# The layers' rotary tables made three items later in GpSimd's list

## The chip, the cores and the metric

The kernel runs on the eight cores of one Trainium2 chip. Each core has five engines with an instruction list of its own: TensorE (PE), VectorE (DVE), ScalarE (ACT), GpSimd (POOL) and SyncE (SP), which issues the transfers. Engines wait for each other on semaphores only. Each core computes one of the eight sequences, with its own copy of all weights, and no core waits for another. The metric is the device time of the slowest core, in microseconds (us).

## The reference

A sequence of 512 tokens of width 128 goes through four blocks with a layer norm behind each: a memory filter over 40 taps, a local transformer of six layers, a gated recurrence, and a mixture of experts. The change lies in the six layers, which in short are:

```python
for i in range(6):
    x = attn_layer(shift_tokens(x), Wqkv[i], q_scale[i], k_scale[i], Wo[i]) + x
    x = ffn_layer(shift_tokens(x), ln_g[i], ln_b[i], W1[i], b1[i], W2[i], b2[i]) + x
# inside attn_layer, 16 heads of 64, windows of 32 tokens
q = l2norm(q) * qs
k = l2norm(k) * ksc
q = q * cos * scale + rotate_half(q) * sin * scale
k = k * cos * inv + rotate_half(k) * sin * inv
out = local_attention(q, k, v)
```

The kernel multiplies the rotary factors with `qs` and `ksc` once for each layer and each 128 tokens. This product is the table of which the change speaks.

## The kernel before

`stage_layers` cuts the sequence into 4 units of 128 tokens (`UNITS`). With 6 layers there are 24 items (`ITEMS`), item i being unit i mod 4 of layer i div 4; layers are counted from 0 here. Each engine's list is written by hand as a loop over steps. A call such as `rotate(s, 0, 1)` does part 0 of item s - 1; the last number is the lag. The numbers of steps are an engine's own: step 10 of GpSimd is not at the time of step 10 of VectorE. What counts is the order within each engine and the semaphores.

An item goes this way. TensorE projects q and k in four banks (L564), ScalarE squares them (L785), VectorE multiplies each bank with the table's cosines (`rotate`, L1078) and sines (L1084) and sums the squares (L1109). GpSimd takes the floor of the sums (`floors`, L942), their power -0.5 (`root`, L954), adds the two halves of the rotation (`add`, L962) and scales k by its norm (`norm`, L971). Then follow scores, exponentials, the weighing by the sums (`normalise`, L504, half on GpSimd), values and output. For the layer norm VectorE makes the variance (L1168), GpSimd its root (`ln_root`, L999) and VectorE the diagonal matrix with it (`diagonal`, L1175), from which TensorE spreads it (L698).

GpSimd's step s of before has, in this order: roots, adds, floors and norms of item s-5, the products of item s-6, `table_of(s, 0)` for item s (L934), the first floor of item s-4, and `ln_root` of item s-7. The table of the first unit of a layer waits for the layer's scale row:

```python
if u == 0:
    pool.wait_ge(scale_in, 16 * (l + 1))
need(pool, rot_sin, (i - 2 * UNITS + 1) * NQK)
pool.tensor_tensor(tab[...], table[:, u, :], scale[:, l % 2, :], ALU.mult).then_inc(tab_done, 1)
```

SyncE goes over the items too. At the first unit of layer l it issues `scales(l + 1)` (L521), which waits until the first table of layer l is made, and then the two transfers that mix neighbouring values (`vmix`, L548 and L549), which wait for the values of the item. At the last unit of layer l it issues the late weights of layer l + 1 (L526 to L529) behind them. So `scales(l + 1)` of layer l stands right behind the late weights of layer l. VectorE's `rotate` of bank 0 waits for the item's table; `next_weights` splits the next layer's weights in high and low parts (L1038) at the last unit of a layer.

## Time and profile before

| | |
|---|---|
| three runs, us | 994.64, 999.77, 999.22; median 999.22 |
| profiled execution, us | 1005.22 |
| its spans by core, us | 983.3 to 1003.4 |
| busy on core 3: PE, DVE, ACT, POOL | 839.0, 843.5, 661.7, 476.9 us |
| layers (items' tables) on core 3 | 46.8 to 462.3 us after the start |

The profile is of one execution. Its span runs from the first to the last instruction of a core; the time of the execution is a little longer. Busy shares are means over stages: GpSimd is busy nine tenths of the time in the layers and hardly at all in the recurrence behind them.

### The profile page before, as it was taken

Reading aid. Unit: us, or ns where it says so; the run is one execution under the profiler, and the core shown is the slowest. Engines: PE = TensorE matmul, PEld = TensorE weight load, DVE = VectorE, ACT = ScalarE, POOL = GpSimd, SP = SyncE. Lnnn points to the kernel's source line nnn. Section 1 sums busy time; section 2 is a strip of 40 time slices with the busy share of each in tenths; the row PEclk is TensorE's granted clock in tenths of the full one; section 3 lists DMA queues with packets and bytes.
Section 4 is the critical chain, followed back from the end, with each engine's and each line's share of the span. In section 5 each row is a group of like instructions: output and inputs, shape, how many; then the busy total and the mean of one; then the engine's idle time right before and its main releaser. Section 6 shows DMA issues by size and latency. Waiting matters only on the chain. (4 is left out here: it accounts for less than half of the span.)

```text
span 1003.4 us, 37604 instructions; the slowest of 8 cores (983.3 to 1003.4 us)
## 1 busy us (share of the span) xinstructions
PE 839.0 (84%) x14714; PEld 667.7 (67%) x14714; DVE 843.5 (84%) x3314; ACT 661.7 (66%) x2474; POOL 476.9 (48%) x480
## 2 busy tenths in 40 slices
PE   7356989998997999999999876888788777777686
PEld 3234768877785887788778765666666666666453
DVE  7276888897897889789989637999999999999775
ACT  1125888997996999799889853554554555555333
POOL 0279979987996988899889510000000000000102
PEclk9668999999998999999999985555555555555689
DMA  4213020311303032030221001000000000000000
GB/s 115 69 22 74 12 62 12 86 50 25 75 12 62 12 85 58 16 76 11 65 60 30 12 2 30 5 4 4 5 4 4 4 4 5 4 4 5 1 1 10
DMA packets 16544, 30.07 MB, mean 30 GB/s; under 512 B 4056, under 2 KB 7408, under 8 KB 16368
## 3 DMA queue, kind: packets, MB, share of 16 engines
q1 hardware_dynamic: 16368, 27.68, 11.3%
q8 instruction: 116, 1.90, 0.8%
q14 instruction: 60, 0.49, 0.2%
HBM read 21.12 MB, written 0.26 MB: 21 GB/s over the span
## 5 line engine op out<-in xcount | busy, mean ns | idle before, releaser
L1788 DVE TENSOR_SCALAR sb_rec_scaled_w<-sb_keep_lru_w,sb_rec_state 128x128 f32<-128x128 f32 x1024 | 247.0, 282 | 1.6
L821 ACT ACTIVATE sb_lay_prob<-ps_lay_bankS,sb_lay_nmax,sb_lay_rn 128x128 f32<-128x128 f32 x384 | 172.0, 476 | 5.4 <-DVE sb_lay_nmax L1127 5.0
L564 PE MATMUL ps_lay_bankA<-sb_keep_wqkv,sb_lay_xs 128*128 128x512 f32 x432 | 143.1, 443 | 27.9 <-DVE sb_keep_wqkv L1038 14.4
L954 POOL TENSOR_TENSOR sb_lay_rn<-sb_lay_floor,sb_keep_power 128x8 f32<-128x8 f32 x96 | 160.5, 1672 | 4.2
L1834 DVE TENSOR_TENSOR_SCAN sb_rec_state<-sb_rec_factor,sb_rec_state 128x2 f32<-128x2 f32 x1024 | 144.3, 161 | 13.6 <-ACT sb_rec_factor L1694 5.7
L962 POOL TENSOR_TENSOR sb_lay_rot<-sb_lay_rot,sb_lay_rotb 128x512 f32<-128x512 f32 x96 | 125.9, 1322 | 0.4 <-DVE sb_lay_rotb L1084 0.4
L564 PEld LDWEIGHTS ps_lay_bankA<-sb_keep_wqkv,sb_lay_xs 128*128 128x128 f32 x432 | 74.7, 200 | 42.1 <-issue 14.7
L1481 PE MATMUL ps_keep_a0even<-sb_rec_factor,sb_rec_scaled_w 128*32 128x1 f32 x2040 | 72.9, 202 | 29.1 <-ACT sb_rec_factor L1694 6.9
L1481 PE MATMUL ps_keep_a0odd<-sb_rec_factor,sb_rec_scaled_w 128*32 128x1 f32 x2048 | 73.1, 202 | 26.3 <-DVE sb_rec_scaled_w L1788 4.9
L1694 ACT ACTIVATE sb_rec_factor<-ps_keep_a0even 128x1 f32<-128x1 f32 x256 | 44.2, 173 | 75.1 <-PE ps_keep_a0even L1481 74.8
L1694 ACT ACTIVATE sb_rec_factor<-ps_keep_a0odd 128x1 f32<-128x1 f32 x256 | 44.2, 173 | 71.1 <-PE ps_keep_a0odd L1481 71.0
L1481 PEld LDWEIGHTS ps_keep_a0even<-sb_rec_factor,sb_rec_scaled_w 128*32 128x32 f32 x2040 | 51.9, 142 | 51.9 <-DVE sb_rec_scaled_w L1788 30.9
L821 ACT ACTIVATION_READ_ACCUMULATOR sb_lay_prob<-ps_lay_bankS,sb_lay_nmax,sb_lay_rn 128x1 f32 x384 | 85.3, 222 | 0.0
L1764 POOL TENSOR_TENSOR sb_rec_base<-sb_keep_x,sb_keep_xn 128x256 f32<-128x256 f32 x2 | 1.7, 838 | 175.2 <-DVE sb_rec_state L1834 175.2
L1481 PEld LDWEIGHTS ps_keep_a0odd<-sb_rec_factor,sb_rec_scaled_w 128*32 128x32 f32 x2048 | 52.1, 142 | 48.6 <-DVE sb_rec_scaled_w L1788 33.4
L176 POOL TENSOR_TENSOR sb_rec_in_rstd<-sb_rec_in_var,sb_keep_power 128x1 f32<-128x1 f32 x4 | 2.2, 545 | 160.3 <-DVE sb_rec_in_var L172 160.3
L1481 PE MATMUL ps_rec_a1odd<-sb_rec_factor,sb_rec_scaled_w 128*32 128x1 f32 x2048 | 72.3, 200 | 4.7 <-ACT sb_rec_factor L1694 4.4
L785 ACT ACTIVATE sb_lay_sq<-ps_lay_bankA 128x512 f32<-128x512 f32 x96 | 60.3, 629 | 22.8 <-PE ps_lay_bankA L564 22.8
L1078 DVE TENSOR_TENSOR sb_lay_rot<-ps_lay_bankA,sb_lay_tab 128x512 f32<-128x512 f32 x96 | 65.5, 682 | 11.0 <-ACT sb_lay_sq L785 5.4
L1481 PE MATMUL ps_rec_a1even<-sb_rec_factor,sb_rec_scaled_w 128*32 128x1 f32 x2040 | 72.2, 201 | 0.8 <-ACT sb_rec_factor L1694 0.5
L1084 DVE TENSOR_TENSOR sb_lay_rotb<-ps_lay_bankA,sb_lay_tab 128x256 f32<-128x256 f32 x192 | 71.5, 413 | 1.0 <-POOL sb_lay_rot L962 1.0
L1109 DVE TENSOR_REDUCE sb_lay_ss<-sb_lay_sq 128x8 f32<-128x512 f32 x96 | 64.8, 676 | 0.1
(351 smaller groups left out, 2195.5 us busy)
## 6 DMA issues: line engine op xcount, KB each, us to landing
sb_keep_wraw<-att_wqkv SPq DMA_DIRECT2D x36, 256.0 KB, 5.7
sb_lay_vmix<-sb_lay_vtok SPq DMA_DIRECT2D x48, 128.0 KB, 2.3
sb_lay_wo<-att_wo SPq DMA_DIRECT2D x6, 512.0 KB, 4.5
sb_lay_w<-ffn_w SPq DMA_DIRECT2D x6, 384.0 KB, 4.9
sb_keep_wraw<-moe_w SPq DMA_DIRECT2D x6, 256.0 KB, 5.4
sb_lay_w<-ffn_w SPq DMA_DIRECT2D x6, 192.0 KB, 5.2
sb_lay_scale<-att_scale SPq DMA_DIRECT2D x6, 128.0 KB, 6.0
sb_keep_lru_w<-lru_w SPq DMA_DIRECT2D x1, 576.0 KB, 6.4
```

The lines of the kernel that those rows point to most:

```text
L564: last = pe.matmul(bank[:, :], xs[a][:, i % 2, :], wqkv[c][:, j, :], start=(n == 0), stop=(n == 2))
L785: act.activation(sq[:, j % 2, :], bankA[j % 2][:, :], ACT.Square).then_inc(sq_done, 1)
L821: last = act.activation(prob[:, place, :], bankS[:, q % 2, k * P:(k + 1) * P], ACT.Exp, bias=nmax[:, place:place + 1], scale=rn[:, i % 2, ...
L954: pool.tensor_tensor(rn[:, i % 2, j, :], floor[:, i % 2, j, :], keep["power"][:, 0:1].broadcast_to([P, HB]), ALU.pow).then_inc(rn_done, 1)
L962: pool.tensor_tensor(rot[:, i % 2, j, :], rot[:, i % 2, j, :], rotb[:, j % 2, :], ALU.add).then_inc(added, 1)
L1078: dve.tensor_tensor(rot[:, i % 2, j, :].rearrange("p (h e) -> p h e", e=DH), part, cos, ALU.mult).then_inc(rot_cos, 1)
L1084: last = dve.tensor_tensor(rotb[:, j % 2, :].rearrange("p (h e) -> p h e", e=DH)[:, :, a:a + H2], part[:, :, c:c + H2], sin, ALU.mult)
L1109: dve.tensor_reduce(ss[:, i % 2, j, :], sq[:, j % 2, :].rearrange("p (h e) -> p h e", e=DH), AX.X, ALU.add).then_inc(ss_done, 1)
L1481: last = pe.matmul(out[m:m + COLS, :], weights[:, m:m + COLS], src, start=start, stop=stop, skip_group_check=True)
L1694: act.activation(factor[n][:, 1, t:t + 1], column(n, t), ACT.Sigmoid, scale=-1.0).then_inc(kept_scaled[n], 1)
L1788: dve.tensor_scalar(scaled_w[n][:, t % 2, :], w[:, W_HF[n], :], v[n][:, t:t + 1], None, ALU.mult).then_inc(kept_scaled[n], 1)
L1834: dve.tensor_tensor_scan(state[n][:, BEFORE:TO, t + 1], factor[n][:, :, t], state[n][:, V:TO + 1, t], 0.0, ALU.mult, ALU.add).then_inc(v_d ...
```

## The change

On all engines the lags in the layers become smaller by one, with the limits that hang on them (`LAST_LAG` 9 to 8, `GROUPS`). This alone leaves all orders as they were. `table_of` is the one call whose lag doesn't fall: it goes from 0 to 2. So the table of item i+3 gives its place to that of item i.

```diff
@@ GpSimd
             for s in steps():
-                if s == 6:
+                if s == 5:
                     b3_parts()
...
-                norm(s, 3, 5)
-                normalise(s, 2, 6)
-                normalise(s, 3, 6)
-                table_of(s, 0)
-                floors(s, 0, 4)
-                ln_root(s, 7)
+                norm(s, 3, 4)
+                normalise(s, 2, 5)
+                normalise(s, 3, 5)
+                table_of(s, 2)
+                floors(s, 0, 3)
+                ln_root(s, 6)
@@ VectorE
-                rotate(s, 0, 1)
-                squares(s, 0, 1)
-                maximum(s, 0, 2)
+                rotate(s, 0, 0)
+                squares(s, 0, 0)
+                maximum(s, 0, 1)
```

TensorE, VectorE, ScalarE and SyncE keep their lists to the word. On GpSimd three places show what moves. The first is the beginning of the layers, ahead of the first floor (L942) of item 0; `-` is before, `+` the change.

```order
 L1004 MEMSET sb_lay_vtok 128x1024
 L934 TENSOR_TENSOR sb_lay_tab<-sb_keep_table,sb_lay_scale 128x256 [waits lay_scale_in,keep_table_in]
-L934 TENSOR_TENSOR sb_lay_tab<-sb_keep_table,sb_lay_scale 128x256 x3
-L934 TENSOR_TENSOR sb_lay_tab<-sb_keep_table,sb_lay_scale 128x256 [waits lay_scale_in]
+L934 TENSOR_TENSOR sb_lay_tab<-sb_keep_table,sb_lay_scale 128x256
 L942 ISA
 L942 TENSOR_SCALAR sb_lay_floor<-sb_lay_ss 128x8 [waits lay_ss_done]
```

Five tables stood there and two stand there now; the wait for the scale row of layer 1 is no more among them.

The second is GpSimd's list around the first floor of item 12, ahead of the root (L999) of item 9. `sb_lay_tab` is the table, `lay_scale_in` the semaphore of the scale row. Before:

```order
L942 TENSOR_SCALAR sb_lay_floor<-sb_lay_ss 128x8 [waits lay_ss_done]
L954 TENSOR_TENSOR sb_lay_rn<-sb_lay_floor,sb_keep_power 128x8 [waits lay_k_scaled,lay_floor_done]
L971 TENSOR_TENSOR sb_lay_rot<-sb_lay_rot,sb_lay_rn 128x512 [waits lay_rn_done,lay_added]
L504 TENSOR_TENSOR sb_lay_prob<-sb_lay_prob,sb_lay_rsum 128x512 [waits lay_rsum_done] x2
L934 TENSOR_TENSOR sb_lay_tab<-sb_keep_table,sb_lay_scale 128x256 [waits lay_rot_sin,lay_scale_in]
L942 TENSOR_SCALAR sb_lay_floor<-sb_lay_ss 128x8 [waits lay_ss_done]
L999 TENSOR_TENSOR sb_lay_rstd<-sb_lay_var,sb_keep_power 128x1 [waits lay_var_done]
```

And now:

```order
L942 TENSOR_SCALAR sb_lay_floor<-sb_lay_ss 128x8 [waits lay_ss_done]
L954 TENSOR_TENSOR sb_lay_rn<-sb_lay_floor,sb_keep_power 128x8 [waits lay_k_scaled,lay_floor_done]
L971 TENSOR_TENSOR sb_lay_rot<-sb_lay_rot,sb_lay_rn 128x512 [waits lay_rn_done,lay_added]
L504 TENSOR_TENSOR sb_lay_prob<-sb_lay_prob,sb_lay_rsum 128x512 [waits lay_rsum_done] x2
L934 TENSOR_TENSOR sb_lay_tab<-sb_keep_table,sb_lay_scale 128x256 [waits lay_rot_sin]
L942 TENSOR_SCALAR sb_lay_floor<-sb_lay_ss 128x8 [waits lay_ss_done]
L999 TENSOR_TENSOR sb_lay_rstd<-sb_lay_var,sb_keep_power 128x1 [waits lay_var_done]
```

The table in this place was that of item 16, the first of layer 4, and waited for its scale row; it is now that of item 13, with no such wait. The same holds, some layers earlier or later, for the places ahead of the first floors of items 4, 8 and 16.

The third is the end of the layers, ahead of the first floor of item 20. Before:

```order
L971 TENSOR_TENSOR sb_lay_rot<-sb_lay_rot,sb_lay_rn 128x512 [waits lay_rn_done,lay_added]
L504 TENSOR_TENSOR sb_lay_prob<-sb_lay_prob,sb_lay_rsum 128x512 [waits lay_rsum_done] x2
L942 TENSOR_SCALAR sb_lay_floor<-sb_lay_ss 128x8 [waits lay_ss_done]
L999 TENSOR_TENSOR sb_lay_rstd<-sb_lay_var,sb_keep_power 128x1 [waits lay_var_done]
L954 TENSOR_TENSOR sb_lay_rn<-sb_lay_floor,sb_keep_power 128x8 [waits lay_exp_done,lay_floor_done]
```

And now:

```order
L971 TENSOR_TENSOR sb_lay_rot<-sb_lay_rot,sb_lay_rn 128x512 [waits lay_rn_done,lay_added]
L504 TENSOR_TENSOR sb_lay_prob<-sb_lay_prob,sb_lay_rsum 128x512 [waits lay_rsum_done] x2
L934 TENSOR_TENSOR sb_lay_tab<-sb_keep_table,sb_lay_scale 128x256 [waits lay_rot_sin]
L942 TENSOR_SCALAR sb_lay_floor<-sb_lay_ss 128x8 [waits lay_ss_done]
L999 TENSOR_TENSOR sb_lay_rstd<-sb_lay_var,sb_keep_power 128x1 [waits lay_var_done]
L954 TENSOR_TENSOR sb_lay_rn<-sb_lay_floor,sb_keep_power 128x8 [waits lay_exp_done,lay_floor_done]
```

There was no table here, since all 24 were made; now that of item 21 stands here, and those of items 22 and 23 ahead of the first floors of items 21 and 22.

## Rows read from the trace of the kernel before

**Rows 1.** Cores: span and mean granted clock of each core.

```profile
core 3: 1003.4 us, clock 0.792
core 4: 989.9 us, clock 0.794
```

**Rows 2.** Waits, core 3: total us, times, longest us.

```profile
POOL sb_lay_tab L934 <- DMA sb_lay_scale<-att_scale: 26.6, 6, 6.4
...
DVE sb_lay_diag L1175 <- POOL sb_lay_rstd L999: 23.0, 17, 5.5
...
PE ps_lay_bankW L698 <- DVE sb_lay_diag L1175: 14.5, 5, 4.9
```

**Rows 3.** GpSimd in order of time, start of layer 3 (start, us, idle before).

```profile
308.97 2.04 POOL L504 TENSOR_TENSOR sb_lay_prob<-sb_lay_prob,sb_lay_rsum 128x512 f32<-128x512 f32 x2 [0.74 <-DVE sb_lay_rsum L1135]
317.43 0.72 POOL L934 TENSOR_TENSOR sb_lay_tab<-sb_keep_table,sb_lay_scale 128x256 f32<-128x256 f32 x1 [6.42 <-DMA sb_lay_scale<-att_scale]
...
318.32 0.58 POOL L999 TENSOR_TENSOR sb_lay_rstd<-sb_lay_var,sb_keep_power 128x1 f32<-128x1 f32 x1
```

**Rows 4.** VectorE in order of time, the same stretch.

```profile
312.15 1.28 DVE L1038 TENSOR_TENSOR sb_keep_wqkv<-sb_keep_wraw,sb_keep_wqkv 128x512 fp32r<-128x512 f32 x2
318.94 0.28 DVE L1175 TENSOR_SCALAR sb_lay_diag<-sb_keep_ident,sb_lay_rstd 128x128 f32<-128x128 f32 x1 [5.50 <-POOL sb_lay_rstd L999]
```

**Rows 5.** SyncE's DMA issues in order of time, the same stretch.

```profile
307.44 0.57 SPq L526 DMA_DIRECT2D sb_lay_wo<-att_wo  x1
...
309.48 0.43 SPq L521 DMA_DIRECT2D sb_lay_scale<-att_scale  x1
```

**Rows 6.** TensorE in order of time, the same stretch.

```profile
319.27 0.79 PE L698 MATMUL ps_lay_bankW<-sb_lay_diag,sb_keep_ones 128*128 128x128 f32 x2 [4.92 <-DVE sb_lay_diag L1175]
```

**Rows 7.** Stretches, core 3: busy us of each engine, granted clock, DMA share.

```profile
319.00:338.00 19.00, 18.57 (x167) 15.03 (x168) 16.91 (x39) 13.02 (x34) 17.30 (x17) 0.88 0.07 16
338.00:358.00 20.00, 19.79 (x212) 16.23 (x210) 17.99 (x42) 18.21 (x54) 18.37 (x20) 1.00 0.25 60
```

**Rows 8.** The table's instructions, core 3: ns min/median/max, starts.

```profile
L934 POOL TENSOR_TENSOR sb_lay_tab<-sb_keep_table,sb_lay_scale x24: 722/726/3905, 46.8 to 462.3; 128x256 f32<-128x256 f32 x24
```

**Rows 9.** GpSimd and VectorE where item 20 comes in, core 3.

```profile
486.66 1.09 POOL L999 TENSOR_TENSOR sb_lay_rstd<-sb_lay_var,sb_keep_power 128x1 f32<-128x1 f32 x1 [1.61 <-DVE sb_lay_var L1168]
...
487.83 0.28 DVE L1175 TENSOR_SCALAR sb_lay_diag<-sb_keep_ident,sb_lay_rstd 128x128 f32<-128x128 f32 x1
```

**Rows 10.** GpSimd's root L999 of items 0, 16 and 20, core 3.

```profile
118.05 1.09 POOL L999 TENSOR_TENSOR sb_lay_rstd<-sb_lay_var,sb_keep_power 128x1 f32<-128x1 f32 x1 [0.27 <-DVE sb_lay_var L1168]
...
463.81 1.09 POOL L999 TENSOR_TENSOR sb_lay_rstd<-sb_lay_var,sb_keep_power 128x1 f32<-128x1 f32 x1 [0.55 <-DVE sb_lay_var L1168]
...
546.19 1.09 POOL L999 TENSOR_TENSOR sb_lay_rstd<-sb_lay_var,sb_keep_power 128x1 f32<-128x1 f32 x1 [1.03 <-DVE sb_lay_var L1168]
```

**Rows 11.** GpSimd and VectorE at the first items.

```profile
46.79 2.76 POOL L934 TENSOR_TENSOR sb_lay_tab<-sb_keep_table,sb_lay_scale 128x256 f32<-128x256 f32 x4 [3.25 <-DMA sb_lay_scale<-att_scale]
53.56 3.90 POOL L934 TENSOR_TENSOR sb_lay_tab<-sb_keep_table,sb_lay_scale 128x256 f32<-128x256 f32 x1 [4.01 <-DMA sb_lay_scale<-att_scale]
58.83 0.24 POOL L942 TENSOR_SCALAR sb_lay_floor<-sb_lay_ss 128x8 f32<-128x8 f32 x1 [1.36 <-DVE sb_lay_ss L1109]
...
53.19 3.69 DVE L1038 TENSOR_TENSOR sb_keep_wqkv<-sb_keep_wraw,sb_keep_wqkv 128x512 fp32r<-128x512 f32 x6
```

**Rows 12.** The same root, core 4.

```profile
116.89 1.09 POOL L999 TENSOR_TENSOR sb_lay_rstd<-sb_lay_var,sb_keep_power 128x1 f32<-128x1 f32 x1 [0.27 <-DVE sb_lay_var L1168]
...
450.38 1.09 POOL L999 TENSOR_TENSOR sb_lay_rstd<-sb_lay_var,sb_keep_power 128x1 f32<-128x1 f32 x1 [0.54 <-DVE sb_lay_var L1168]
...
532.65 1.09 POOL L999 TENSOR_TENSOR sb_lay_rstd<-sb_lay_var,sb_keep_power 128x1 f32<-128x1 f32 x1 [1.06 <-DVE sb_lay_var L1168]
```

**Rows 13.** GpSimd's table of item 9; VectorE's first rotation of item 6.

```profile
162.72 0.73 POOL L934 TENSOR_TENSOR sb_lay_tab<-sb_keep_table,sb_lay_scale 128x256 f32<-128x256 f32 x1
...
180.37 0.69 DVE L1078 TENSOR_TENSOR sb_lay_rot<-ps_lay_bankA,sb_lay_tab 128x512 f32<-128x512 f32 x1 [0.58 <-ACT sb_lay_sq L785]
```

More of the change, by code:

```diff
@@ L364, in stage_layers @@
     ITEMS = DEPTH * UNITS
-    LAST_LAG = 9
+    LAST_LAG = 8
     LAST = (WPB - 1) * WIN
@@ L759, in _ @@
                     entry.pe_deviation(pe, u)
-                scores(s, 0, 3)
-                turn_p(s, 1, 4)
-                turn_qk(s, 3, 3)
-                variance(s, 5)
-                project_qk(s, 2, 2)
-                u = entering(s, 6)
+                scores(s, 0, 2)
+                turn_p(s, 1, 3)
+                turn_qk(s, 3, 2)
+                variance(s, 4)
+                project_qk(s, 2, 1)
+                u = entering(s, 5)
                 if u is not None:
                     entry.pe_variance(pe, 2 * u)
-                turn_p(s, 2, 4)
-                values(s, 0, 4)
-                spread(s, 5)
-                turn_p(s, 3, 4)
-                u = entering(s, 6)
+                turn_p(s, 2, 3)
+                values(s, 0, 3)
+                spread(s, 4)
+                turn_p(s, 3, 3)
+                u = entering(s, 5)
                 if u is not None:
@@ L881, in _ @@
             for s in steps():
+                u = entering(s, 6)
+                if u is not None:
+                    entry.act_square_x(act, u)
+                copy_p(s, 3, 4)
+                gelu(s, 0, 5)
+                square(s, 3, 2)
+                gelu(s, 1, 5)
+                gelu(s, 2, 5)
+                next_weights(s, (2, 3), 2)
+                copy_o(s, 1, 4)
+                exponentials(s, 2, 3)
+                copy_qk(s, 0, 2)
+                copy_qk(s, 1, 2)
+                exponentials(s, 3, 3)
@@ L915, in _ @@
-                copy_p(s, 1, 4)
-                copy_qk(s, 3, 3)
-                exponentials(s, 0, 3)
-                exponentials(s, 1, 3)
-                copy_p(s, 2, 4)
-                square(s, 2, 2)
-                affine(s, 5)
-                copy_o(s, 0, 4)
+                next_weights(s, (0, 1), 1)
+                copy_p(s, 1, 3)
+                copy_qk(s, 3, 2)
+                exponentials(s, 0, 2)
+                exponentials(s, 1, 2)
+                copy_p(s, 2, 3)
+                square(s, 2, 1)
@@ L924, in _ @@
+                affine(s, 4)
+                copy_o(s, 0, 3)
         @block.gpsimd
@@ L1006, in _ @@
             for s in steps():
-                if s == 6:
+                if s == 5:
                     b3_parts()
-                u = entering(s, 9)
+                u = entering(s, 8)
                 if u is not None:
                     entry.pool_root(pool, 2 * u)
-                root(s, 0, 5)
-                add(s, 0, 5)
-                add(s, 1, 5)
-                u = entering(s, 9)
+                root(s, 0, 4)
+                add(s, 0, 4)
+                add(s, 1, 4)
+                u = entering(s, 8)
                 if u is not None:
                     entry.pool_root(pool, 2 * u + 1)
-                floors(s, 1, 5)
-                root(s, 1, 5)
-                floors(s, 2, 5)
-                add(s, 2, 5)
-                root(s, 2, 5)
-                norm(s, 2, 5)
-                add(s, 3, 5)
-                floors(s, 3, 5)
-                root(s, 3, 5)
-                norm(s, 3, 5)
-                normalise(s, 2, 6)
-                normalise(s, 3, 6)
-                table_of(s, 0)
-                floors(s, 0, 4)
-                ln_root(s, 7)
+                floors(s, 1, 4)
+                root(s, 1, 4)
+                floors(s, 2, 4)
+                add(s, 2, 4)
+                root(s, 2, 4)
+                norm(s, 2, 4)
+                add(s, 3, 4)
+                floors(s, 3, 4)
+                root(s, 3, 4)
+                norm(s, 3, 4)
[4 more added lines that the diff above has]
+                ln_root(s, 6)
         @block.vector
```

151 lines of the change are left out of this document (68 added, 83 removed).

## The prediction

> **What bounds the kernel now.** I read the spans of the cores first [rows 1]. The program shares nothing between cores, so its time is that of the slowest: core 3, 1003.4 us, in a profiled execution that took 1005.22 us as a whole. So 1.82 us lie around the span. Core 4 ends at 989.9 us, though all eight run the same list of instructions.
>
> Then the waits [rows 2]. Among them is one that needs no arithmetic to finish: GpSimd's rotary table waits 26.6 us in 6 places, at most 6.4 us, for the scale row that SyncE loads. The order of time at one of them shows what it holds up [rows 3 to 6]. GpSimd has finished its two products at 311.01 (308.97 plus 2.04). Its next instruction is the table of item 16, the first of layer 4, and it starts at 317.43, 6.42 us later. The scale row was issued at 309.48, behind the layer's late weights on the same queue [rows 5]; it is issued at that point because SyncE's list puts `scales(4)` behind the mixed values of item 11. Behind the table stands the layer norm's root of item 9 (317.43 table, 318.32 root) [rows 3]. VectorE ends its two splits at 313.43 (312.15 plus 1.28) and waits 5.50 us for that root before it scales the diagonal [rows 4]. TensorE then waits 4.92 us for the diagonal [rows 6]. All engines stop, so this wait lies on the path.
>
> TensorE pays once more behind it. In the stretch from 319 to 338 its granted clock is 0.88 and not the 1.00 of the next one [rows 7], so for a while it ran at the lower of its two levels, 1.2 and not 2.4 GHz, after it had been idle for 4.92 us.
>
> **The change, part by part.** All engines lose one step of lag but the table's lag rises from 0 to 2, so only the table moves against the rest: that of item i goes to where that of item i+3 stood. Nothing moves on TensorE, VectorE, ScalarE or SyncE, and the number of tables stays 24, of 0.726 us each in the median [rows 8].
>
> *1. The four waits inside the pipeline go.* The first tables of layers 2 to 5 (items 8, 12, 16, 20) now stand three items, some 60 us, behind the point where they stood, and a scale row lands within 8 us of its issue (309.48 to 317.43 in [rows 3, 5]). The wait at this table becomes zero. What that is worth I do not take from the waits but from a part of this kernel that lacks them. The last layer's successor has no table: in the stretch where item 20 comes in, GpSimd goes without a table. There it waits 1.61 us for the variance, and the diagonal of VectorE starts without any wait [rows 9]. All else in that step is as in the other layer starts: six blocks of the next weights are split there too. So the period of four items from the root of item 16 to that of item 20 is my model of a layer without the wait. On core 3 it is 546.19 - 463.81 = 82.38 us, and the four periods before it took 463.81 - 118.05 = 345.76 us [rows 10]. 345.76 - 4 x 82.38 = **16.2 us** saved on core 3. The slow stretches of TensorE behind the waits are in this sum, since they lie in the same periods.
>
> The other bounds for this term: VectorE's waits for the root sum to 23.0 us in 17 places [rows 2], of which a part (those of the ordinary steps) stays; and the scale waits without the first two (3.25 and 4.01, [rows 11]) are 26.6 - 3.25 - 4.01 = 19.3 us. 16.2 is below both, since a layer start has its own later waits. The same sum on core 4: periods of 450.38 - 116.89 = 333.49 against 4 x (532.65 - 450.38) = 329.08, so only 4.4 us [rows 12]. Its transfers landed sooner. Hence the cores come together: core 3 ends at 1003.4 - 16.2 = 987.2, core 4 at 989.9 - 4.4 = 985.5. Core 3 stays the slowest, so the gain counts in full in the profiled execution: 1005.2 - 16.2 = 989.0.
>
> *2. The start.* Before, five tables are made ahead of the first floor, the fifth after a wait of 4.01 us and taking 3.90 us instead of 0.73, beside VectorE's six splits (53.19 to 56.88). GpSimd still waits 1.36 us for the first sum of squares at 58.83 behind it [rows 11]. So taking the three tables and the wait away gives nothing here, unless the splits were held by the table: 3.69 us for six is 0.62 each, and the split pair at [rows 4] takes 1.28 for two, 0.64 each. I take zero; the bounds are 0 and 0.1 us.
>
> *3. The three tables at the end.* Items 21 to 23 now have theirs ahead of the floors of items 20, 21 and 22, where there was none. That is 3 x 0.73 = 2.2 us if nothing covers them. At the first of the three GpSimd waits 1.61 us for the variance [rows 9], more than a table, so it costs nothing; at the next two I expect the same, as GpSimd waits 0.55 us for the same variance behind a table at item 16 and 1.03 without one at item 20 [rows 10]. Zero taken, bounds 0 and 2.2 us.
>
> *4. Is the table still in time?* This is what speaks against the change, so I looked for the smallest distance. The table of item 6 now stands where item 9's stood, ending at 162.72 + 0.73 = 163.45; VectorE's first rotation of item 6 starts at 180.37 [rows 13]: 16.9 us to spare, and that cover is three times the largest wait removed. SyncE's `scales(4)` waits for the count of the table of item 12. This now stands ahead of the floor of item 11, a whole item before the issue at 309.48 [rows 5], so that some 20 us (a quarter of 82.38) remain. The buffer of a table is free once the rotations of item i-8 are over, far behind. Cost zero.
>
> A word on the neighbour. One table took 3905 ns where the median is 726 [rows 8], beside the splits [rows 11]. The Trainium skill ("SBUF — State Buffer", Who interferes with whom) says that a GpSimd instruction and a VectorE one with two SBUF inputs take one shared port pair in turn, the second to issue being blocked whole. By that rule the three tables at new places could be held too. If each were held as that one was, 3 x (3.9 - 0.73) = 9.5 us would be lost, and the time would be 994.5. The trace agrees with the rule for that one table, but its median says that at the places which the tables keep they have their plain length, so I give no chance of its own to a hold.
>
> **From the profiled execution to the runs.** The median of the runs shown, 999.22 us, is 6.0 below the profiled 1005.22. If the 6.0 lies outside the scale waits, the gain is the whole 16.2 and the time 983.0. If it all lies in them (the waits are of transfers, which differ most between cores), only 10.2 is left to gain and the time is 989.0. The root of item 0 starts at 118.05 on core 3 and 116.89 on core 4 [rows 10, 12], so the start, too, varies; the layers without wait hardly do (82.38 and 82.27). I take nearly the middle, leaning to the first: 14.2 us, **985.0 us**.
>
> **The rivals.**
> - *The waits are shorter in unprofiled runs*, as on core 4: 4.4 us saved, 999.2 - 4.4 = 994.8, just within the 0.5% (5.0 us) that a measurement of this kernel can tell from no change. For it: core 4 runs the same program. Against it: were the waits that short, the slowest core would end near core 4's 989.9, not at 999.22 - 1.82 = 997.4. Chance 0.05.
> - *Another wait takes the place of the removed one at a layer start.* The split pair keeps VectorE busy until 313.43, and values and exponentials go on beside it; of the 5.50 us only a part would come through. If half of the 16.2 did, 999.2 - 8.1 = 991.1. Against it stands the start of item 20, which is that case in the flesh, with no wait ahead of the diagonal [rows 9]. Chance 0.08.
> - *The table comes too late (the other side).* At its new place it stands behind the norms of item i-2 and the products of item i-3. If GpSimd were more than 16.9 us later against VectorE than in [rows 13], the first rotation would wait in every one of 23 items; each microsecond beyond adds 23 us, and 0.3 us beyond with no gain left would give 999.2 + 7 = 1006. It decides only when the distance is gone, and GpSimd gets earlier by the change. Chance 0.02.
> - *Nothing moves at all*: the wait goes but the end is set elsewhere. The stop of all engines at 313 to 319 excludes it nearly. Chance 0.01.
> - The forecast, 983 to 989: 0.84.
>
> **How the numbers follow.** The range takes in both ends of the step from profile to runs, 983.0 and 989.0, below them 3 to 4 us for cores whose plain layers or starts are shorter, above them 2.2 us for uncovered tables: 979.5 to 991. It leaves out the first, third and fourth rival, and part of the second. Faster by over 0.5%: 0.84 + 0.08 = 0.92. Within 0.5%: 0.05 + 0.01 = 0.06. Slower: 0.02.
>
> **What the profile of the changed kernel would show.** GpSimd's waits of the table for the scale row fall from 26.6 us in 6 places to about 3.3 in one, the first. VectorE's longest wait for the root, 5.50 us, falls below 1 us. TensorE's wait of 4.92 us for the diagonal is gone and its clock reads 1.00 in the layers. Every period of four items is within 1.5 us of 82.38, and the spans of cores 3 and 4, 13.5 us apart before, come within 5 us of each other. Step 3 is right if the period of items 16 to 20 stays within 0.5 us of 82.38; step 4 if no rotation waits for GpSimd's table. A new wait of more than 1 us at the diagonal, or periods of 84 us, would prove me wrong; so would runs whose slowest core hardly waited for scale rows before.

## The result, and the profile after

| | before | changed |
|---|---|---|
| runs shown, us | 994.64, 999.22, 999.77, 1021.24; median 999.5, without the last 999.22 | 984.84, 986.77, 987.37, 988.32; median 987.07 |
| ratio | | 0.9893 [0.9862, 0.9924] |
| profiled execution, us | 1005.22 | 988.32 |
| its spans by core, us | 983.3 to 1003.4 | 977.2 to 986.5 |

The kernel became faster by 1.1% [0.8, 1.4], 10.7 us by the ratio. Two later measurements of the same kernel beside other experiments gave 0.9916 [0.989, 0.9941] and 0.9917 [0.9878, 0.9955], about 8.3 us. (The ratios, and the means of spans further down, leave out disturbed runs such as that of 1021.24 us; the medians of the experiments are over all runs.) The forecast was 985.0 us in a range of 979.5 to 991.0; the median lies 2.1 us above it and inside the range.

The spans of the cores come first, as before [rows 1]. Core 3, which ended last before, is now the first to end; core 5 is the slowest.

```profile
core 3: 977.2 us, clock 0.795
core 4: 980.8 us, clock 0.794
core 5: 986.5 us, clock 0.794
```

The waits of core 5, in total us, times and longest us, answer to [rows 2]. The table's wait is down to one place, the first row of all. VectorE's wait for the root is 7.4 us in 13 places with 0.7 the longest, where it was 23.0 in 17 with 5.5. TensorE's for the diagonal is 1.2 us in one place, where it was 14.5 in five.

```profile
DVE sb_lay_diag L1175 <- POOL sb_lay_rstd L999: 7.4, 13, 0.7
...
POOL sb_lay_tab L934 <- DMA sb_lay_scale<-att_scale: 3.8, 1, 3.8
```

The place of [rows 3 and 4], the start of layer 3, on the same core 3 in order of time: GpSimd, then VectorE. The table follows the two products at once, and the root of item 9 comes 1.22 us behind the table's start; it waits only for VectorE's variance. The diagonal starts without a wait, where it waited 5.50 us.

```profile
295.60 2.04 POOL L504 TENSOR_TENSOR sb_lay_prob<-sb_lay_prob,sb_lay_rsum 128x512 f32<-128x512 f32 x2 [0.74 <-DVE sb_lay_rsum L1135]
297.59 0.73 POOL L934 TENSOR_TENSOR sb_lay_tab<-sb_keep_table,sb_lay_scale 128x256 f32<-128x256 f32 x1
...
298.81 1.09 POOL L999 TENSOR_TENSOR sb_lay_rstd<-sb_lay_var,sb_keep_power 128x1 f32<-128x1 f32 x1 [0.28 <-DVE sb_lay_var L1168]
```

```profile
298.78 1.29 DVE L1038 TENSOR_TENSOR sb_keep_wqkv<-sb_keep_wraw,sb_keep_wqkv 128x512 fp32r<-128x512 f32 x2
299.98 0.28 DVE L1175 TENSOR_SCALAR sb_lay_diag<-sb_keep_ident,sb_lay_rstd 128x128 f32<-128x128 f32 x1
```

The stretches of core 3 around it, with the busy time of each engine and the granted clock behind the parentheses, answer to [rows 7]. The first lies right behind the diagonal, as the stretch of 0.88 did before; its clock is 1.00, and so is that of the next.

```profile
300.00:318.00 18.00, 17.84 (x200) 15.08 (x197) 16.90 (x40) 16.80 (x49) 17.55 (x16) 1.00 0.08 17
319.00:338.00 19.00, 18.43 (x203) 15.17 (x201) 17.39 (x39) 17.20 (x52) 17.81 (x18) 1.00 0.28 80
```

The table's own instructions (ns min, median, max) on core 3 answer to [rows 8]: the one of 3905 ns is gone, and none of the 24 is longer than 735 ns, at the new places at the end of the layers neither.

```profile
L934 POOL TENSOR_TENSOR sb_lay_tab<-sb_keep_table,sb_lay_scale x24: 716/727/735, 43.6 to 499.7; 128x256 f32<-128x256 f32 x24
```

Last, the roots of items 0, 16 and 20 on core 5, now the slowest, against [rows 10].

```profile
117.02 1.09 POOL L999 TENSOR_TENSOR sb_lay_rstd<-sb_lay_var,sb_keep_power 128x1 f32<-128x1 f32 x1 [0.27 <-DVE sb_lay_var L1168]
```

```profile
447.49 1.09 POOL L999 TENSOR_TENSOR sb_lay_rstd<-sb_lay_var,sb_keep_power 128x1 f32<-128x1 f32 x1 [0.55 <-DVE sb_lay_var L1168]
...
529.87 1.09 POOL L999 TENSOR_TENSOR sb_lay_rstd<-sb_lay_var,sb_keep_power 128x1 f32<-128x1 f32 x1 [1.04 <-DVE sb_lay_var L1168]
```

So on the core that sets the end, the four periods from the root of item 0 to that of item 16 took 447.49 - 117.02 = 330.47 us, against 345.76 before: 15.3 us less. The fifth took 82.38, as before. The start gave 118.05 - 117.02 = 1.0, the rest behind item 20 gave 0.6 (457.2 before, 456.6 now). That is all of the 16.9 us between the two profiled executions, though it compares two cores: core 3 itself became 26.2 us faster and core 5 3.2 us slower (983.3 before), 5.2 of which is its start (root of item 0 at 111.78 before).

### The profile page after: what moved, and what is told of

Read it like the earlier page. It is cut to its first block and busy times, and to the rows that moved or that the text cites. A ratio compares the mean times of both kernels' runs of the same rounds, so it can differ in the third digit from the quotient of the medians.

```text
span 986.5 us, 37604 instructions; the slowest of 8 cores (977.2 to 986.5 us)
## 1 busy us (share of the span) xinstructions
PE 834.7 (85%) x14714; PEld 665.2 (67%) x14714; DVE 842.7 (85%) x3314; ACT 661.3 (67%) x2474; POOL 476.6 (48%) x480
## 5 line engine op out<-in xcount | busy, mean ns | idle before, releaser
L1078 DVE TENSOR_TENSOR sb_lay_rot<-ps_lay_bankA,sb_lay_tab 128x512 f32<-128x512 f32 x96 | 65.3, 681 | 11.8 <-ACT sb_lay_sq L785 10.7
L785 ACT ACTIVATE sb_lay_sq<-ps_lay_bankA 128x512 f32<-128x512 f32 x96 | 60.5, 632 | 22.0 <-PE ps_lay_bankA L564 21.9
L1116 DVE TENSOR_REDUCE sb_lay_smax<-ps_lay_bankS 128x8 f32<-128x1024 f32 x48 | 58.3, 1215 | 8.9 <-PE ps_lay_bankS L643 7.6
```

The costliest lines, as they stand in the source:

```text
L785: act.activation(sq[:, j % 2, :], bankA[j % 2][:, :], ACT.Square).then_inc(sq_done, 1)
L1078: dve.tensor_tensor(rot[:, i % 2, j, :].rearrange("p (h e) -> p h e", e=DH), part, cos, ALU.mult).then_inc(rot_cos, 1)
L1116: dve.tensor_reduce(smax[:, g * 2 * HQ:(g + 1) * 2 * HQ], bankS[:, :, :].rearrange("p b (h e) -> p (b h) e", e=P), AX.X, ALU.max, negate=T ...
```

## The experiments

Three questions were open. Is the removed wait for the scale row all of the gain, or do the tables' new places (no third table beside VectorE's splits at the start, three more at the end) have a share? What made the row late: its place in SyncE's list, or the late weights ahead of it? And why do some layer starts of the changed kernel still take longer than others? Line numbers in rows of some of these kernels are up to 2 higher than in the kernel printed above.

**The table stays, the row comes early.** Before, with the scale row of layer l + 2 issued at the last item of layer l, ahead of its mixed values.

```diff
-                need(sp, tab_done, (l - 1) * UNITS + 1)
+                need(sp, tab_done, max((l - 1) * UNITS, min(l, 1)))
...
-                if u == 0 and l + 1 < DEPTH:
-                    scales(l + 1)
+                if i == 0:
+                    scales(1)
+                if u == UNITS - 1 and l + 2 < DEPTH:
+                    scales(l + 2)
```

> The kernel before with only SyncE's list changed: the scale row of layers 2 to 5 is issued one item earlier, ahead of the mixed values of the last unit of the layer two before, and GpSimd's list stays that of before (tables three items ahead, five at the start, none in the last three items). Theory A (all of the gain is the four waits of GpSimd's table for its scale row): the wait of the table for the row falls from 26.6 us in 6 places to the first two (7 to 8 us), the periods of four items fall to 81.4 to 82.4 us on every core, or up to 2.5 us more where a layer start is a slow one, and the ratio to before is that of the change, 0.986 to 0.992. Theory B (the place of the table in GpSimd's list is what counts, as the fewer tables at the start or the tables at the end): the ratio is 0.997 to 1.003, or lies between the two by the share of the place.

Measured: 988.73 us, ratio 0.9907 [0.987, 0.9944]. On every core the table waits for a row in two places only, those of items 0 and 4, for 4.0 to 8.2 us in all. Core 0:

```profile
POOL sb_lay_tab L936 <- DMA sb_lay_scale<-att_scale: 7.2, 2, 4.1
```

No table was moved, and the time is that of the change. So the four waits are the gain.

**Only four tables move, by one item.** Before, with the tables of items 8, 12, 16 and 20 made one item later and all others where they stood.

```diff
-                table_of(s, 0)
+                first = lambda i: i >= 2 * UNITS and i % UNITS == 0
+                if first(s - 1):
+                    table_of(s, 1)
+                if not first(s):
+                    table_of(s, 0)
```

> The kernel before, with only the first tables of layers 2 to 5 (items 8, 12, 16, 20) made one item later; all 20 other tables stand where they stood before. Theory A: one item is about 20 us and a scale row lands within 8 us of its issue, so the four waits are gone and the ratio is that of the change, 0.986 to 0.992, with periods of 81.4 to 82.4 us. Theory B (three items are needed, or the other 20 tables matter): waits of some us remain at these tables, or the ratio stays above 0.995.

Measured: 990.31 us, ratio 0.9913 [0.9883, 0.9942]. Core 3 waits as in the kernel before this one:

```profile
POOL sb_lay_tab L934 <- DMA sb_lay_scale<-att_scale: 5.1, 2, 3.1
```

One item of distance is enough, and the other twenty tables need not move.

**The changed kernel again**, on the chip of these two.

> The changed kernel itself, beside the others on the same chip, for comparison. Both theories: ratio to before 0.986 to 0.992. It also shows again how much cores differ at their layer starts: 22.0 us from root to root where VectorE's copy of the attended tokens takes 0.47 us for its two halves, 22.9 or 24.4 where it takes 1.37.

Measured: 990.02 us, ratio 0.9916 [0.989, 0.9941]. The two ways to the same end and the change itself are within 1.6 us of each other. What the three tables at the start do beside the splits, and the three at the end, is worth nothing that can be measured.

**The wait put back, first try.** The changed kernel, with each scale row issued three items later, so that it stands as close ahead of its table as before.

```diff
-                if u == 0 and l + 1 < DEPTH:
+                if i == 0:
+                    scales(1)
+                if i >= UNITS and u == UNITS - 1 and l + 1 < DEPTH:
                     scales(l + 1)
```

> The changed kernel with only SyncE's list changed: the scale rows of layers 2 to 5 are issued three items later, right behind the mixed values of the item whose successor's first floor stands behind the table in GpSimd's list. So the wait is put back at the table's new place. Theory A: GpSimd's table waits again in four places, 2 to 6 us each (a little less than before, since no late weights stand ahead of the row in the queue there), VectorE waits at the diagonal behind it, and the time is 5 to 14 us above the changed kernel, a ratio to before of 0.993 to 1.002. Theory B: the time stays within 2 us of the changed kernel, 0.987 to 0.991.

Measured: 989.86 us, ratio 0.9913 [0.988, 0.9947]. The wait did not come back, which was not expected. Core 3, first SyncE's issue, then GpSimd's table:

```profile
194.03 0.56 SPq L521 DMA_DIRECT2D sb_lay_scale<-att_scale  x1
```

```profile
198.38 0.73 POOL L936 TENSOR_TENSOR sb_lay_tab<-sb_keep_table,sb_lay_scale 128x256 f32<-128x256 f32 x1
```

From issue to table 4.35 us pass, and the row is there. In [rows 3, 5] 7.95 us passed. These are two places; over the four rows of layers 2 to 5 on all eight cores a row lands 3.1 to 4.9 us behind its issue here (mean 3.6), and 3.6 to 7.9 before (mean 5.4). The longest wait for one of these rows on any core is 0.6 us (core 4). The difference between the two places is that the late weights do not stand ahead of the row here. As a test of the wait it decides nothing; as a hint it led to the next two.

**The wait put back with the weights.** The changed kernel, with the late weights and behind them the scale row at the third unit of a layer. This restores what stood ahead of the row as well.

```diff
-                if u == 0 and l + 1 < DEPTH:
-                    scales(l + 1)
+                if i == 0:
+                    scales(1)
...
-                if u == UNITS - 1 and l + 1 < DEPTH:
+                if u == UNITS - 2 and l + 1 < DEPTH:
                     late_weights(l + 1)
+                    if l:
+                        scales(l + 1)
```

> The changed kernel with SyncE's list changed: from layer 1 on the late weights of the next layer and, right behind them, the scale row of the layer after are issued behind the mixed values of a layer's third item. So the row again has four larger transfers ahead of it, and the first floor behind its table in GpSimd's list is that of the next item, as in the kernel before. Theory A (the waits cost the time, and they are made by the transfers ahead of the row): GpSimd's table waits in four places for the row, 1.5 to 6 us each, and the ratio to before is 0.993 to 1.002. Theory B (the changed order itself gives the gain): the ratio stays at that of the change, 0.987 to 0.992, with or without the waits.

Measured: 1001.48 us, ratio 1.0017 [0.9998, 1.0036]. Here is the whole gain lost with all tables at their new places. The row stands at the same point of SyncE's list as in the first try, behind the mixed values of the third item; only the four late weights have come between. They cost it 2.07 us of issuing (below) and about 1.1 us in landing (3.6 to 6.5 us, mean 4.7, against a mean of 3.6 there). Core 2, the slowest: its waits, SyncE's list from the first late weight to the row, and GpSimd.

```profile
POOL sb_lay_tab L936 <- DMA sb_lay_scale<-att_scale: 16.6, 5, 4.3
DVE sb_lay_diag L1177 <- POOL sb_lay_rstd L1001: 16.0, 17, 3.1
...
PE ps_lay_bankW L700 <- DVE sb_lay_diag L1177: 7.3, 5, 2.5
```

```profile
279.26 0.58 SPq L526 DMA_DIRECT2D sb_lay_wo<-att_wo  x1
...
281.33 0.43 SPq L521 DMA_DIRECT2D sb_lay_scale<-att_scale  x1
```

```profile
287.91 0.72 POOL L936 TENSOR_TENSOR sb_lay_tab<-sb_keep_table,sb_lay_scale 128x256 f32<-128x256 f32 x1 [4.26 <-DMA sb_lay_scale<-att_scale]
```

The chain is that of [rows 3 to 6] again: table, root, diagonal, TensorE. From the root of item 0 to that of item 20 this core takes 425.8 us, 13.0 more than core 5 of the change (412.9); its waits for scale rows sum to 16.6, of which 3.6 belong to the first row. The sum of the waits is not the whole account of a core, though: from item 0 to item 20 core 0 takes 415.1 us with waits of 7.7, but core 1 takes 423.2 with 8.9.

**The control: only the weights move.**

```diff
-                if u == UNITS - 1 and l + 1 < DEPTH:
+                if u == UNITS - 2 and l + 1 < DEPTH:
                     late_weights(l + 1)
```

> The control for the run that put the wait back: the changed kernel with the late weights issued behind the mixed values of a layer's third item, as there, but with the scale rows where the change has them, so that no table waits for one. Theory A (the row's wait is what cost that run its gain): the ratio to before is near that of the change, 0.987 to 0.994, and the periods of four items are 81.4 to 83 us. Rival (moving the weights itself cost it, since in that run the last period, which has no row, was up to 83.3 us too): the ratio is 0.996 or above, with no wait for a row in the trace.

Measured: 990.82 us, ratio 0.9898 [0.9862, 0.9934]; the changed kernel beside it, below, 992.17. So the loss of the experiment before is not that of the weights' place. The expected periods were missed: they go up to 84.0 us, the longest with starts of 24.3 and 24.4 us, which the changed kernel has too. The waits on core 2:

```profile
DVE sb_lay_diag L1175 <- POOL sb_lay_rstd L999: 7.4, 13, 0.8
...
POOL sb_lay_tab L934 <- DMA sb_lay_scale<-att_scale: 3.5, 1, 3.5
```

> The changed kernel once more beside the control, for a comparison on the same chip: ratio to before 0.987 to 0.994.

Measured: 992.17 us, ratio 0.9917 [0.9878, 0.9955].

**The row ahead of the weights.** Before, with all tables in place and the row at nearly the old time, but ahead of the four late transfers instead of behind them.

```diff
-                if u == 0 and l + 1 < DEPTH:
-                    scales(l + 1)
+                if i == 0:
+                    scales(1)
...
                 if u == UNITS - 1 and l + 1 < DEPTH:
+                    if l + 2 < DEPTH:
+                        scales(l + 2)
                     late_weights(l + 1)
```

> The kernel before with one swap in SyncE's list: the scale row of layers 2 to 5 is issued ahead of the four late weights instead of behind them, some 2 us sooner and with nothing large before it. GpSimd's list is that of before. Theory C (it is the transfers ahead of the row in its queue that make the wait, not the short distance): the row lands within 4.4 us of its issue, GpSimd's table waits at most 1 us for it, nothing waits at the diagonal beyond 0.8 us, and the ratio is that of the change, 0.987 to 0.993. Theory D (the distance is what is too short): waits of 2 us and more remain, ratio 0.995 or above.

Measured: 993.58 us, ratio 0.9944 [0.9923, 0.9966]: about half of the gain. All six waits are still there, but shorter. Core 2, SyncE and GpSimd at a layer start:

```profile
POOL sb_lay_tab L936 <- DMA sb_lay_scale<-att_scale: 10.4, 6, 3.1
```

```profile
218.13 1.61 SPq L521 DMA_DIRECT2D sb_lay_scale<-att_scale  x1
219.79 0.43 SPq L526 DMA_DIRECT2D sb_lay_wo<-att_wo  x1
```

```profile
220.52 2.04 POOL L504 TENSOR_TENSOR sb_lay_prob<-sb_lay_prob,sb_lay_rsum 128x512 f32<-128x512 f32 x2 [1.00 <-DVE sb_lay_rsum L1137]
224.10 0.74 POOL L936 TENSOR_TENSOR sb_lay_tab<-sb_keep_table,sb_lay_scale 128x256 f32<-128x256 f32 x1 [1.54 <-DMA sb_lay_scale<-att_scale]
```

The table starts 5.97 us behind the row's issue, having waited 1.54, and the longest wait of the diagonal on this core is 0.8 (on core 4 it is 1.5). Neither theory came out whole. Over the four rows on eight cores a row lands 4.7 to 6.4 us behind its issue, mean 5.3, never within the 4.4 of theory C, and hardly sooner than before (mean 5.4): what the swap gained is the 2 us by which the row is issued earlier. So both were at work: the row was issued late, and it took long, with heavy transfers around it on either side, where without them it landed within 4.9. The change removes the first and makes the second harmless.

**How far may a table move?** The changed kernel with all tables one item later still.

```diff
-                table_of(s, 2)
+                table_of(s, 3)
```

> The changed kernel with all tables one item later still, four items behind the place of before, right ahead of the first floor of their own item. By the rows of before the table of item 6 would end at 182.85 us, where the first rotation of item 6 starts at 180.37, and behind the table stands the same item's floor. Theory A (the distance left by the change is 17 us, and one item of 20 us more uses it up): VectorE waits for GpSimd's table at the first rotation of nearly every item, 2 to 4 us, and the time is 40 to 90 us above the change, a ratio of 1.03 to 1.08. Rival (tables are ready early enough anywhere): the ratio stays below 1.0.

Measured: 1042.99 us, ratio 1.044 [1.0402, 1.0479]. The list of waits names the table in 19 places of VectorE's rotation, and in four more a matmul that was long done. On core 3 the rotation starts 0.03 us behind the end of its table in all items but the first. Core 3: these waits, and one place on GpSimd and VectorE.

```profile
DVE sb_lay_rot L1078 <- POOL sb_lay_tab L934: 60.5, 19, 7.9
...
DVE sb_lay_rot L1078 <- PE ps_keep_a0odd L594: 12.4, 4, 3.1
```

```profile
189.47 0.72 POOL L934 TENSOR_TENSOR sb_lay_tab<-sb_keep_table,sb_lay_scale 128x256 f32<-128x256 f32 x1
```

```profile
190.22 0.69 DVE L1078 TENSOR_TENSOR sb_lay_rot<-ps_lay_bankA,sb_lay_tab 128x512 f32<-128x512 f32 x1 [3.08 <-PE ps_keep_a0odd L594]
```

The table ends at 190.19 and the rotation starts at 190.22. (This is one of the four that are put down to the matmul.) The edge of prediction step 4 is real and one item away: an item takes 81.4 / 4 = 20.3 us, the distance was 16.9, so 3.4 us are missing each time, and the waits are (60.5 + 12.4) / 23 = 3.2. The price is 43 us over the kernel before and 52 to 55 over the change (by the ratios), since it is paid in almost every item.

**The slower starts.** In the changed kernel the time from the root of a layer's first item to the next root takes one of three values, over 8 cores and 5 starts: 22.0 us (30 times), 22.85 (6) or 24.4 (4). In all 40 the value goes with one pair of VectorE's copies (L1152, the attended tokens in two halves). Core 5 in one of 24.4, VectorE, GpSimd and TensorE:

```profile
133.71 1.37 DVE L1152 COPY sb_lay_xs<-sb_lay_xa 64x128 f32<-64x128 f32 x2
...
140.08 1.22 DVE L1116 TENSOR_REDUCE sb_lay_smax<-ps_lay_bankS 128x8 f32<-128x1024 f32 x1 [2.16 <-PE ps_lay_bankS L643]
```

```profile
133.95 1.04 POOL L971 TENSOR_TENSOR sb_lay_rot<-sb_lay_rot,sb_lay_rn 128x512 f32<-128x512 f32 x1
```

```profile
135.13 0.49 PE L684 MATMUL ps_lay_bankW<-sb_lay_xs,sb_keep_mean 128*128 128x128 f32 x2 [0.75 <-DVE sb_lay_xs L1152]
...
137.38 2.06 PE L632 MATMUL ps_lay_bankS<-sb_lay_kT,sb_lay_qT 64*128 64x128 f32 x16
```

And core 3 at the same place, in one of 22.0:

```profile
130.69 0.47 DVE L1152 COPY sb_lay_xs<-sb_lay_xa 64x128 f32<-64x128 f32 x2
...
134.66 1.21 DVE L1116 TENSOR_REDUCE sb_lay_smax<-ps_lay_bankS 128x8 f32<-128x1024 f32 x1
```

```profile
130.94 1.13 POOL L971 TENSOR_TENSOR sb_lay_rot<-sb_lay_rot,sb_lay_rn 128x512 f32<-128x512 f32 x1
```

```profile
131.22 0.49 PE L684 MATMUL ps_lay_bankW<-sb_lay_xs,sb_keep_mean 128*128 128x128 f32 x2
...
132.79 1.16 PE L632 MATMUL ps_lay_bankS<-sb_lay_kT,sb_lay_qT 64*128 64x128 f32 x16
```

GpSimd's norm (L971) starts 0.24 or 0.25 us behind the pair in both. On core 5 the norm takes 1.04 and the pair 1.37, ending as the norm ends; on core 3 the norm takes 1.13 and the pair 0.47. It is so in all 40 starts of this kernel: a pair of 0.47 goes with a norm of 1.12 or 1.13, a pair of 1.37 with one of 1.04. So one of the two is held each time. The second copy of the pair and the norm start within 0.01 us of each other on both cores, so the rows don't tell which was first. The Trainium skill ("SBUF — State Buffer", Who interferes with whom) states this: the shared port pair goes to whoever issues first, for its whole instruction, and a copy can want it. By that rule one of the two is always held, and the trace agrees, with 0.09 us on the one side and 0.9 on the other.

On core 5 TensorE then idles 0.75 us ahead of the mean (L684), 1.07 us having gone just before. In the 4 us behind, its granted clock is 0.59, on core 3 it is 1.00; the rows are stretches as above.

```profile
136.00:140.00 4.00, 4.00 (x39) 2.44 (x37) 1.92 (x5) 1.34 (x4) 2.92 (x4) 0.59 0.67 240
```

```profile
133.00:137.00 4.00, 4.00 (x54) 3.38 (x54) 4.00 (x9) 3.04 (x10) 3.72 (x5) 1.00 0.71 256
```

The score products (L632) take 2.06 us there against 1.16 on core 3, and VectorE waits 2.16 us for them. In the starts of 22.85 the same two idles are there, but the clock holds (1.00 from 219 to 223 us on core 5) and this wait is 0.57.

To test it, the mean goes behind the projection on TensorE, where the held copy is no longer waited for:

```diff
                     entry.pe_candidate(pe, u)
-                mean(s, 4)
                 project_qk(s, 1, 1)
+                mean(s, 4)
                 u = entering(s, 5)
```

> The changed kernel with one swap in TensorE's list: the mean of the attended tokens stands behind the projection of q's second bank instead of ahead of it. Theory E (a layer start of 22.9 or 24.4 us instead of 22.0 comes from VectorE's copies of the attended tokens taking 1.37 instead of 0.47 us, for which TensorE waits 0.75 us more at the mean, and in some places so that its clock falls): TensorE has 0.95 us of other work for that time, the starts of 24.4 us are gone and those of 22.9 shrink to below 22.3, and the time is 1 to 4 us below the change (0.9985 to 0.996 of it). Rival (the held copy delays VectorE itself, TensorE's wait is a symptom): starts of 22.9 us remain and the time stays within 1 us of the change.

Measured: 985.5 us, ratio 0.9872 [0.9836, 0.9908]. Core 3 in a start with a held pair:

```profile
128.76 1.37 DVE L1152 COPY sb_lay_xs<-sb_lay_xa 64x128 f32<-64x128 f32 x2
...
132.89 1.21 DVE L1116 TENSOR_REDUCE sb_lay_smax<-ps_lay_bankS 128x8 f32<-128x1024 f32 x1
```

```profile
128.46 1.66 PE L564 MATMUL ps_lay_bankA<-sb_keep_wqkv,sb_lay_xs 128*128 128x512 f32 x6 [1.12 <-DVE sb_lay_xs L1062]
130.18 0.49 PE L684 MATMUL ps_lay_bankW<-sb_lay_xs,sb_keep_mean 128*128 128x128 f32 x2
```

The copy is held as before, but no idle stands ahead of the mean, and `smax` (L1116) starts without a wait. Of 25 starts with a held pair 24 now take 22.2 us instead of 22.85 or 24.4. (Fourteen take 22.0. The two left take 23.0; they are on cores 0 and 1, whose mean clock is 0.782 and 0.781 in this execution, where cores 4 to 7 read 0.795 to 0.800.) The mechanism is shown by these rows. The time alone wouldn't have shown it: the intervals of the change and of this kernel overlap.

**The start of the layers.** TensorE waits 13.66 us for the first split weights there, and VectorE 7.17 us for a vector of the recurrence (`lru_vec`), which stands ahead of the splits in its list though nothing needs it so early. Core 5 of the change:

```profile
51.99 0.48 DVE L1211 TENSOR_SCALAR sb_keep_bias<-sb_keep_ident,sb_keep_lru_vec 128x128 f32<-128x128 f32 x2 [7.17 <-DMA sb_keep_lru_vec<-lru_vec]
```

```profile
53.40 2.90 PE L564 MATMUL ps_lay_bankA<-sb_keep_wqkv,sb_lay_xs 128*128 128x512 f32 x6 [13.66 <-DVE sb_keep_wqkv L1038]
```

The edit puts these products into step 3 of VectorE's loop.

```diff
-            dve.wait_ge(keep["lru_in"], 32)
-            lru_vec = keep["lru_vec"]
...
             for s in steps():
+                if s == 3:
+                    dve.wait_ge(keep["lru_in"], 32)
+                    lru_vec = keep["lru_vec"]
...
                 rotate(s, 2, 1)
```

> The changed kernel with VectorE's list changed at the start of the layers: the small products with the recurrence's vectors, which wait for their own transfer (7.2 us of idle time on core 5 of the changed kernel, until 51.99 us), stand no more ahead of the six splits of the first weights but in the loop's fourth step. Theory F (this wait holds up TensorE's first projection, which waits 13.7 us for the splits, and so moves everything behind it): the root of item 0 starts 5 to 7 us earlier on every core, 107 to 113 us instead of 112 to 118.5, the periods behind stay, and the time is 4 to 7.5 us below the change, a ratio to before of 0.980 to 0.988. Rival (the first table's scale row or another transfer, landing at 47.5 us, ends the start next): the root of item 0 moves by less than 2 us.

Measured: 980.66 us, ratio 0.9812 [0.9777, 0.9847]. The root of item 0 comes at 108.4 to 111.5 us on the eight cores, after 112.2 to 118.5 in the change.

> The changed kernel with both edits: the splits of the first weights ahead of the recurrence's vectors, and the mean behind the projection of q's second bank. If the two are independent, the ratio to before is 0.976 to 0.985 (5 to 7 us at the start and 1 to 4 us at the layer starts below the change), all starts of layers take 22.0 to 22.3 us, and it beats every kernel of this study.

With both edits: 978.03 us, ratio 0.9779 [0.974, 0.9818], and spans of 972.8 to 976.0 us. This beats both kernels: by 22 us the one before, by 11 to 14 the changed one (0.9779 against 0.9893 and 0.9917, measured on other occasions). All 40 starts take 22.0 to 22.2 us. Core 3 at the beginning, VectorE, TensorE and GpSimd:

```profile
44.56 4.77 DVE L1038 TENSOR_TENSOR sb_keep_wqkv<-sb_keep_wraw,sb_keep_wqkv 128x512 fp32r<-128x512 f32 x6
```

```profile
45.39 2.90 PE L564 MATMUL ps_lay_bankA<-sb_keep_wqkv,sb_lay_xs 128*128 128x512 f32 x6 [5.83 <-DVE sb_keep_wqkv L1038]
```

```profile
46.25 1.92 POOL L934 TENSOR_TENSOR sb_lay_tab<-sb_keep_table,sb_lay_scale 128x256 f32<-128x256 f32 x2 [2.77 <-DMA sb_lay_scale<-att_scale]
```

The splits start 8 us earlier than on core 5 above and TensorE's wait falls from 13.66 to 5.83. Six splits now take 4.77 us and not 3.69, since GpSimd's two tables fall beside them: two of the splits take 1.22 instead of 0.68 each, and the two tables 1.92 where two plain ones take 1.45.

## Why the prediction was right, and where it missed

The mechanism was right: faster by over 0.5%, by the waits for the scale row.

- *What bounds the kernel.* Right. The row's wait removed without touching a table gives the same time, and put back it takes the gain away again with all tables at their new places.
- *Step 1, 16.2 us in the profiled execution.* 16.9 was measured, 15.3 of it in the four periods, but between core 3 before and core 5 now. On core 3 itself, of which the sum was made, the four periods fell by 19.9 us (345.76 to 325.84). The plain period of item 20 was a good model, but not quite the plain one: on core 3 it held a slower start (22.85 us), and a period without one is 81.4. On other cores it was met twice over, as 83.9 with a start of 24.4. The two errors nearly cancel for the slowest core, which is luck: 330.47 us on core 5 against 4 x 82.38 = 329.52.
- *The cores come together.* Right: cores 3 and 4 are 3.6 us apart after 13.5. That core 3 stays the slowest was wrong. At 977.2 us it is the fastest, since all its starts are of the 22.0 kind and its layers began at 114.00. Core 5 ends at 986.5, where 987.2 was said of core 3; that these are so near is luck as well.
- *Step 2, the start: zero.* Right within the spread. The root of item 0 lies between 112.2 and 118.5 us over the cores, where it was 111.8 to 118.6. From one execution to the other a single core moved more than that: core 3 started 4.05 us earlier, core 5 5.24 later.
- *Step 3, three tables at the end: zero.* Right. Core 5's fifth period is 82.38 as core 3's was, both with a held pair, and where item 20 comes in GpSimd's wait for the variance falls from 1.61 us on core 3 to 0.95 on core 5: the table stands in what was idle time. The bound of "within 0.5 us of 82.38" failed on core 3 (81.38), on the good side and for the reason of the starts. Core 5, GpSimd:

```profile
470.33 1.09 POOL L999 TENSOR_TENSOR sb_lay_rstd<-sb_lay_var,sb_keep_power 128x1 f32<-128x1 f32 x1 [0.95 <-DVE sb_lay_var L1168]
```

- *Step 4, in time.* Right: no rotation waits. For item 6 the distance on core 3 is 16.8 us, where 16.9 was said; the smallest behind item 0, which has no item ahead of it, is that of item 3, 15.6. One item further, it is gone in all items but the first.
- *The hold of the three tables by the neighbour.* Right to give it no chance: the longest table is 740 ns on core 5. The rule itself was at work elsewhere, at the copies.
- *Periods within 1.5 us of 82.38, and the clock at 1.00 in the layers.* Missed in two of the forty: 83.89 (core 1) and 83.97 (core 5), both with a start of 24.4. That is next to the 84 us which the prediction named as a sign against it, but the wait for the row did not come back; it is the held copy. At such a start the clock fell too, to 0.59 over 4 us on core 5.

**The mis-sized step is the last one, "From the profiled execution to the runs".** It had 10.2 us as one end, if the 6.0 us between the profile (1005.22) and the median (999.22) lay all in the waits, and 16.2 as the other, and took 14.2. The ratio gives 10.7 us [7.6, 13.8], the repeats 8.3 and 8.4, the difference of the medians 12.2 (999.22 less 987.07). So the truth was at the first end or a little beyond it. The profile after lies 1.25 us above the median of its runs, not 6.0: the gap closed by 4.8 us as the waits went. (Of each kernel it is one profile.) The better working would have been in the spread of the cores before: in the same execution, by the same sum, core 5 had 2.7 us to gain, core 4 4.4, core 3 16.2 and core 2 20.4. So the waits differ much from core to core for one program, and a profiled execution 6 us over the median may be one in which the waits were long.

The spans of the other executions beside the two repeats are on record and bear this out. The mean over the cores was 994.5 us in the profiled execution of before, but 991.7 and 993.0 in those, and their slowest core ended at 997.3 and 998.8 in the mean and not at 1003.4. In the changed kernel's repeats the mean over the cores was 984.3 and 984.6, the slowest core 988.4 and 990.9. So a core gained 7.4 and 8.4 us in the mean there and the slowest 8.9 and 7.9, where the two profiles say 12.0 and 16.9. A part of the difference may lie in the slower starts, which the prediction did not know: 10 of 40 in the changed kernel's first profile, 28 and 21 of 40 in those of the repeats. How long the waits for the row were in the unprofiled runs no trace shows; that stays open, with the share of the starts there.

## What to carry to other kernels

Where an instruction waits for a transfer with nothing to compute, look at what stands behind it in its engine's list and what stands ahead of the transfer in its queue; one item more between them costs nothing as long as the buffer and the reader allow it. Model the gain by a period of the same kernel that lacks the wait, but check which kind of period it is on several cores. And when a wait for a transfer is removed, take its share in the profile's surplus over the median off the gain first: here the surplus was 6.0 us with the waits and 1.25 without.

## What the runs showed of the hardware

- The same row to 128 partitions (layers 2 to 5, eight cores, from issue to landing) took 3.0 to 4.9 us with no weights next to it in SyncE's list (three kernels, 96 rows), 4.7 to 6.4, mean 5.3, with four weight transfers right behind it, and 3.6 to 7.9, mean 5.4, with them right ahead. Before or behind made hardly a difference to the landing; the 2 us to issue the four come on top when they are ahead.
- A copy pair on VectorE and a multiply on GpSimd that starts 0.24 us later come out in one of two ways: the multiply held by 0.09 us or the copies by 0.9, with nothing in the program to choose. The long way was taken in 10 of 40 starts of one execution of the changed kernel and in 28 of 40 of another. That alone moves a core by 0.85 or 2.4 us a layer.
- TensorE's clock fell to 0.59 over 4 us behind idles of 1.07 and 0.75 us, the second 1.7 us behind the first. Behind the same two idles it stayed at 1.00 at other layer starts of the same core (that of item 4, the stretch from 219 to 223). Of the ten starts of that execution with both idles it fell in four, those of 24.4 us, to 0.59 to 0.68 over 4 us; what decides it the runs don't show.
